# Expert units on the partitions in a mixture of 32, a residual moved ahead of a difference, identity products in an attention stage

## The diff under test

In the mixture the products are turned round: the weights of two experts (128 hidden units) are the stationary operand and 512 tokens the moving one, in 17 chunks for each of eight groups of four tiles. The transposes and the copies behind them go; the hidden units already stand on the partitions for the down products, which run two chunks behind. The routing weights, which are per token and expert, are now transposed on TensorE, copied, written to DRAM and read back repeated over the 64 partitions of each expert, in three blocks of chunks. The ranking is done four tiles at a time, the first within the set-up, and each group of `x` is stored when it is done. Loops over tiles are unrolled. In the encoder the residual moves between the sum and the subtraction. Products of the identity with itself are put into the attention with distances and into the set-up of the mixture; nothing reads them.

```diff
@@ encoder, VectorE
-                def exponent_q(t, j):
+                def largest_q(t):
                     ...
                     nc.vector.tensor_tensor(cc[:, :], dq[:, :], mx[:, :], ALU.add).then_inc(cc_ok, 1)
+
+                def exponent_q(t, j):
                     dve.wait_ge(cc_ok, t + 1)
                     ...
                     if has(1):
-                        exponent_q(t + 1, 1 - j)
+                        largest_q(t + 1)
                     if has(-1):
                         residual(t - 1, 1 - j)
+                    if has(1):
+                        exponent_q(t + 1, 1 - j)
@@
+def keep_clock(nc, k, bank, n):
+    for _ in range(n):
+        nc.tensor.matmul(k.ps[:, bank, 0:P], k.ident[:, :], k.ident[:, :], start=True, stop=True)
@@ attention with distances, TensorE
                     keys_queries(t + 2, j)
+                if has(-1):
+                    keep_clock(nc, k, O_B, 2)
+                elif not has(0):
+                    keep_clock(nc, k, O_B, 3)
+                if has(2):
                     value(t + 2, j)
                     ...
+            keep_clock(nc, k, O_B, 8)
             pe.wait_ge(set_ok, 3)
             run(pe, step)
@@ mixture of 32
+    NV, TURN_AT, LAG = NG * NCH, 10, 2
+    BLOCKS = [(0, 6), (6, 12), (12, NCH)]
...
+        units = [(v, v // NCH, v % NCH) for v in range(NV)]
...
+            def keep(g):
+                sp.wait_ge(ct_ok, g + 1)
+                sp.dma_start(comb_d[:, 512 * g:512 * g + 512], ct[:, :]).then_inc(ct_out, 16)
+                sp.wait_ge(ct_out, 16 * g + 16)
+
+            def spread(g, n):
+                a, b = BLOCKS[n]
+                whole = min(b, NCH - 1)
+                if g:
+                    sp.wait_ge(h_ok, NCH * (g - 1) + b)
+                for two in range(2):
+                    src = pairs[two, a:whole, 512 * g:512 * g + 512]
+                    sp.dma_start(cb[I1 * two:I1 * two + I1, a:whole, :],
+                                 src[None, :, :].to_broadcast([I1, whole - a, 512])).then_inc(back[n], 16)
...
+            def result(a, b, g):
+                sp.wait_ge(x_ok, g + 1)
+                sp.dma_start(by_tile[:, a:b, :], k.x[:, a:b, :]).then_inc(stored, 16)
...
+            def up(v, g, c):
+                rows, b = rows_of(c), GU_B + 2 * (v % 2)
+                if c == 0:
+                    pe.wait_ge(xl_ok, g + 1)
+                if v > 1:
+                    pe.wait_ge(hh_ok, v - 1)
+                pe.nop(nofuse=True)
+                for half, done in ((0, g_mm), (1, u_mm)):
+                    product(nc, ps[0:rows, b + half, :], [wide[:, 2 * half + m, c * P:c * P + rows] for m in range(2)],
+                            [group(m, g) for m in range(2)]).then_inc(done, 1)
+
+            def down(v, g, c):
+                rows = rows_of(c)
+                pe.wait_ge(h_ok, v + 1)
+                if c == 0 and g > 1:
+                    pe.wait_ge(x_ok, g - 1)
+                pe.nop(nofuse=True)
+                for n in range(4):
+                    last = nc.tensor.matmul(ps[:, ACC + g % 2, n * P:n * P + D], hh[0:rows, v % 3, n * P:n * P + P],
+                                            wd[0:rows, c, :], start=c + n == 0, stop=c == NCH - 1 and n == 3)
                 last.then_inc(dn_mm, 1)
...
+            keep_clock(nc, k, ACC + 1, 8)
             for g in range(NG):
+                keep_clock(nc, k, ACC + 1, 1)
...
+            turn_combined(0)
             pe.wait_ge(xf_ok, NG)
+            for v, g, c in units:
+                if v == 1:
+                    pe.wait_ge(sg_sc, 2)
+                up(v, g, c)
+                if v >= LAG:
+                    down(*units[v - LAG])
+                if c == TURN_AT and g < NG - 1:
+                    turn_combined(g + 1)
+            for v, g, c in units[NV - LAG:]:
+                down(v, g, c)
...
+            def silu(v, g, c):
+                act.wait_ge(g_mm, v + 1)
...
+            for v, g, c in units:
+                up(v, g, c)
+                if c == LAG and g:
+                    out(g - 1)
+                if c < 10 and g < NG - 1:
+                    rank(g + 1, c)
+            out(NG - 1)
...
+            def weigh(v, g, c):
+                rows, n = rows_of(c), block_of(c)
+                pool.wait_ge(hh_ok, v + 1)
+                pool.wait_ge(back[n], 16 * (3 if n == len(BLOCKS) - 1 else 2) * (g + 1))
...
+                nc.gpsimd.tensor_tensor(h, h, cb[0:rows, c, :], ALU.mult).then_inc(h_ok, 1)
```

More of the change, by code:

```diff
@@ L2389, in _, with stage_moe1 @@
             run(pool, step)
[L2392 to L2398, removed]
+def stage_moe1(nc, k, bufs, out_dram, comb_d):
+    NX, NG, NCH, RANK_OPS = E1 + 1, T // 4, E1 // 2 + 1, 14
+    NV, TURN_AT, LAG = NG * NCH, 10, 2
+    BLOCKS = [(0, 6), (6, 12), (12, NCH)]
     with ExitStack() as ctx:
@@ L2408, in stage_moe1 @@
         sc = sb("sc", [P, T, E1])
[L2409 to L2415, removed]
+        rest, ms = sb("rest", [P, 4, E1]), sb("ms", [P, 4, E1])
+        gs, gm, top = sb("gs", [P, 4, 8]), sb("gm", [P, 4, 8]), sb("top", [P, 4, 8])
+        tot = sb("tot", [P, 4])
+        gt, eq = sb("gt", [P, 4, 8, 8]), sb("eq", [P, 4, 8, 8])
+        comb, ct, cb = sb("comb", [P, T, NX]), sb("ct", [NX, 512]), sb("cb", [P, NCH, 512])
+        sg, hh = sb("sg", [P, 2, 512]), sb("hh", [P, 3, 512])
         (ln, sh_ok, xv_ok, xa_ok, xt_mm, xf_ok, xh_ok, xl_ok, lg_mm, sg_sc, ones_ok, rk) = [sem(n) for n in (
             "ln sh_ok xv_ok xa_ok xt_mm xf_ok xh_ok xl_ok lg_mm sg_sc ones_ok rk").split()]
-        (xt_ok, gu_mm, sg_ok, hh_raw, hh_ok, tr_mm, tr_ok, dn_mm, cb_ok, x_ok) = [sem(n) for n in (
-            "xt_ok gu_mm sg_ok hh_raw hh_ok tr_mm tr_ok dn_mm cb_ok x_ok").split()]
-        G_B, T_B, ACC = 0, 4, 6
+        (g_mm, u_mm, sg_ok, hh_ok, h_ok, dn_mm, cb_ok, ct_mm, ct_ok, ct_out, x_ok, stored) = [sem(n) for n in (
+            "g_mm u_mm sg_ok hh_ok h_ok dn_mm cb_ok ct_mm ct_ok ct_out x_ok stored").split()]
+        back = [sem(f"back{n}") for n in range(len(BLOCKS))]
+        GU_B, CT_B, ACC = 0, 4, 6
         X_B, L_B = 0, 2
@@ L2424, in stage_moe1, with _ @@
         four = lambda b: ps[:, b, :].rearrange("p (t q) -> p t q", t=4)
+        rows_of = lambda c: P if c < NCH - 1 else I1
+        block_of = lambda c: [n for n, (a, b) in enumerate(BLOCKS) if a <= c < b][0]
+        units = [(v, v // NCH, v % NCH) for v in range(NV)]
         block = ctx.enter_context(nc.Block())
+        @block.sync
+        def _(sp):
+            by_tile = out_dram.rearrange("(t p) d -> p t d", p=P)
+            pairs = comb_d[0:E1, :].rearrange("(c two) n -> two c n", two=2)
+            def keep(g):
[11 more added lines that the diff above has]
+                                 src[None, :, :].to_broadcast([I1, whole - a, 512])).then_inc(back[n], 16)
+                if b > whole:
+                    src = comb_d[E1:NX, 512 * g:512 * g + 512]
+                    sp.dma_start(cb[0:I1, whole, :], src.to_broadcast([I1, 512])).then_inc(back[n], 16)
+            def result(a, b, g):
+                sp.wait_ge(x_ok, g + 1)
+                sp.dma_start(by_tile[:, a:b, :], k.x[:, a:b, :]).then_inc(stored, 16)
+            for g in range(NG):
+                keep(g)
+                for n in range(len(BLOCKS)):
+                    spread(g, n)
+                if g:
+                    result(4 * g - 4, 4 * g, g - 1)
+            result(T - 4, T, NG - 1)
+            sp.wait_ge(stored, 16 * NG)
         @block.tensor
@@ L2436, in route @@
                 last.then_inc(lg_mm, 1)
[L2438 to L2465, removed]
-                last.then_inc(dn_mm, 1)
@@ L2468, in tile, with turn_combined @@
[L2468 to L2482, removed]
+            def turn_combined(g):
+                pe.wait_ge(cb_ok, g + 1)
+                if g:
+                    pe.wait_ge(ct_ok, g)
+                pe.nop(nofuse=True)
+                for n in range(4):
+                    last = nc.tensor.transpose(ps[0:NX, CT_B, n * P:n * P + P], comb[:, 4 * g + n, :], k.ident[:, :])
+                last.then_inc(ct_mm, 1)
@@ new lines, in down @@
+            def down(v, g, c):
[3 more added lines that the diff above has]
+                    pe.wait_ge(x_ok, g - 1)
+                pe.nop(nofuse=True)
+                for n in range(4):
+                    last = nc.tensor.matmul(ps[:, ACC + g % 2, n * P:n * P + D], hh[0:rows, v % 3, n * P:n * P + P],
+                                            wd[0:rows, c, :], start=c + n == 0, stop=c == NCH - 1 and n == 3)
+                last.then_inc(dn_mm, 1)
@@ L2494, in _ @@
             route(NG - 1)
-            pe.wait_ge(xt_ok, 1)
+            turn_combined(0)
             pe.wait_ge(xf_ok, NG)
[L2497 to L2504, removed]
+            for v, g, c in units:
[8 more added lines that the diff above has]
+                down(v, g, c)
         @block.scalar
@@ L2527, in sigmoids, with combined_out @@
```

(207 more changed lines are left out.)

55 lines of the change are left out of this document (2 added, 53 removed).

## The computation

```python
def attention_with_distances(q):                       # 16 heads of 8, per sequence of 32
    qh, kh, vh = proj(q, Wq), proj(q, Wk), proj(q, Wv)
    scores = einsum('bhld,bhsd->bhls', qh, kh) * inv_sqrt_d - slopes * rel
    return einsum('bhls,bhsd->bhld', softmax(scores), vh) @ Wo.T + bo

def mixture_of_32(flat):                               # I = 64, E = 32
    scores = sigmoid(flat @ gate_w.T)
    topk_w, topk_i = _group_topk(scores)               # 4 of 8 groups, then 8 experts
    topk_w = topk_w / clip(topk_w.sum(-1), 1e-12)
    combine = zeros((T, E)).at[arange(T)[:, None], topk_i].add(topk_w)
    for wg, wu, wd, w in experts:                      # all 32, weighted, most by zero
        acc = acc + w[:, None] * ((silu(flat @ wg.T) * (flat @ wu.T)) @ wd.T)
    shared = silu(flat @ shared_gate_w.T) * (flat @ shared_up_w.T) @ shared_down_w.T
    return acc + shared
```

## Where the time went without the edit

| what | value |
|---|---|
| time, median of three runs | 2746.99 us (2746.29 to 2753.16) |
| the profiled execution | 2745.56 us, span 2743.6 us, mean granted clock 0.956 |
| TensorE busy | 2550.0 us, 93% |
| VectorE, ScalarE, GpSimd busy | 1647.3, 1506.5 and 1028.4 us |
| DMA | 132.90 MB, mean 48 GB/s |

### One profiled run, no edit

One profiled execution on the slowest core, in us unless ns is written; L12 is line 12 of the kernel. 1 busy time (PEld: TensorE's weight loads), 2 busy tenths in 40 slices (PEclk: granted clock), 3 DMA queues, 4 the chain that ended last, 5 costly groups with the idle time before them and its releaser, 6 DMA issues. The chain is left out here.

```text
span 2743.6 us, 94744 instructions
## 1 busy us (share of the span) xinstructions
PE 2550.0 (93%) x38959; PEld 2165.7 (79%) x38959; DVE 1647.3 (60%) x3286; ACT 1506.5 (55%) x4047; POOL 1028.4 (37%) x1208
## 2 busy tenths in 40 slices
PE   6999999999988999998589997999999898999998
PEld 5888888888867888876479895777777676999997
DVE  3555555555576666665655545777777565555553
ACT  3555555555466666665544445777777443444443
POOL 2343343343330000003344445666666333344443
PEclk9999999999999999998789998999999796899999
DMA  5322222222161111100100002011010100000001
GB/s 198 125 88 86 86 86 89 95 98 86 37 245 55 38 38 46 38 31 2 56 13 0 0 1 58 23 29 29 23 29 24 51 0 2 1 0 0 0 0 31
DMA packets 41912, 132.90 MB, mean 48 GB/s; under 512 B 5333, under 2 KB 19289, under 8 KB 36953
## 3 DMA queue, kind: packets, MB, share of 16 engines
q1 hardware_dynamic: 41818, 131.56, 14.2%
HBM read 110.58 MB, written 20.97 MB: 48 GB/s over the span
## 5 line engine op out<-in xcount | busy, mean ns | idle before, releaser
L566 POOL TENSOR_TENSOR l_probs<-l_probs,l_rden 128x1024 f32<-128x1024 f32 x128 | 242.4, 1893 | 429.7 <-DVE l_rden L424 429.7
L508 ACT ACTIVATE l_probs<-ps,l_nmax 128x257 f32<-128x257 f32 x512 | 236.3, 474 | 226.2 <-DVE l_nmax L418 226.2
L967 POOL TENSOR_TENSOR l_probs<-l_probs,l_rden 128x1024 f32<-128x1024 f32 x128 | 242.4, 1894 | 171.6 <-DVE l_rden L818 171.6
L418 DVE TENSOR_REDUCE l_nmax<-ps 128x2 f32<-128x514 f32 x256 | 165.4, 687 | 217.4 <-PE ps L303 217.4
L903 ACT ACTIVATE l_probs<-ps,l_nmax 128x257 f32<-128x257 f32 x512 | 236.3, 474 | 59.7 <-DVE l_nmax L812 59.7
L2764 POOL TENSOR_TENSOR m_hh<-m_hh,m_comb_t 128x512 f32<-128x512 f32 (+2 forms) x160 | 143.3, 896 | 224.1 <-DVE m_hh L2690 224.1
L303 PE MATMUL ps<-l_ctxQ,l_q 32*128 32x257 f32 x3072 | 202.6, 392 | 7.1 <-ACT l_probs L508 6.4
L2690 DVE TENSOR_TENSOR m_hh<-ps,m_sg 128x512 f32<-128x512 f32 (+2 forms) x160 | 95.6, 597 | 180.9 <-ACT m_sg L2532 180.7
L812 DVE TENSOR_REDUCE l_nmax<-ps 128x2 f32<-128x514 f32 x256 | 165.5, 688 | 61.2 <-PE ps L704 57.9
L823 DVE COPY l_pT<-ps 128x512 f32<-128x512 f32 x256 | 164.9, 686 | 52.2 <-PE ps L713 48.0
L343 PE MATMUL ps<-l_pT,l_ctxK 128*32 128x128 f32 x6144 | 194.2, 275 | 0.8 <-DVE l_pT L461 0.8
(11 more groups left out here) (372 smaller groups left out, 6734.2 us busy)
## 6 DMA issues: line engine op xcount, KB each, us to landing
l_ctxQ<-in_ctx_q SPq DMA_DIRECT2D x32, 1542.0 KB, 6.5
enc_dash<-kept SPq DMA_DIRECT2D x32, 512.0 KB, 3.3
l_ctxT<-in_ctx_t SPq DMA_DIRECT2D x32, 385.5 KB, 3.3
l_ctxK<-in_ctx_k SPq DMA_DIRECT2D x32, 384.0 KB, 3.1
kept<-enc_va SPq DMA_DIRECT2D x10, 512.0 KB, 3.2
kept<-enc_qsq SPq DMA_DIRECT2D x6, 512.0 KB
kept<-enc_ksq SPq DMA_DIRECT2D x6, 512.0 KB, 2.9
kept<-enc_qfT SPq DMA_DIRECT2D x5, 512.0 KB, 2.9
```

Source lines behind the costliest of these rows:

```text
L418: nc.vector.tensor_reduce(nmax[:, par, 2 * half:2 * half + 2], ps[:, S_B + 2 * half:S_B + 2 * half + 2, 0:NK], AX.X, ALU.max, negate=True) ...
L508: nc.scalar.activation(probs[:, par, hg, :], ps[:, S_B + hg, 0:NK], ACT.Exp, bias=nmax[:, par, hg:hg + 1], accum_out=den[:, par, hg:hg + 1 ...
L566: nc.gpsimd.tensor_tensor(pr, pr, rden[:, b, :, None].to_broadcast([P, HG, NK - 1]), ALU.mult).then_inc(norm_ok, 1)
L967: nc.gpsimd.tensor_tensor(pr, pr, rden[:, b, :, None].to_broadcast([P, HG, K_W]), ALU.mult).then_inc(norm_ok, 1)
```

## On the chip

The edit saved 3.0% of the run time.

The changed kernel takes 2662.86 us (median of four, 2661.88 to 2673.01) against 2746.64 us for the kernel before in the same runs: a ratio of 0.9695, 95% interval 0.9669 to 0.9721, or 84 us less. The forecast was 2675 us, 72 us less.

What follows compares the result with a forecast made beforehand. TensorE was taken to bound all three places. Mixture loop −51, set-up +4, store −5, encoder −16 and distance attention −4 sum to −72 us, giving 2675 us, range 2650 to 2700.

Steps and rivals of the forecast that it cites:

- transposes that TensorE no longer makes: Mixture loop: without transposes of the products, a group of four tiles takes 40.5 us instead of 46.9; −51 us over eight groups.
- The routing weights' way through DRAM: Mixture set-up: only the first group's trip is exposed, against which the first ranking moves into the set-up; +4 us.
- the seven chunks and 16 us: Mixture loop: weights asked for at chunk 10 have seven chunks, about 16 us, to return before a group's first weighting.
- The way to slower that was named: Mixture: returning weights move at only 75 GB/s, a group takes 59 us, the kernel about 2825 us; slower given 0.04.
- The encoder's residual: Encoder: the residual comes ahead of the 1.2 us subtraction, so TensorE's 0.53 us wait per tile goes; −16 us over 31 tiles.
- The identity products: Distance attention: they cost time at the low clock and fill a wait at the high one; −4 us allowed.
- The store: Kernel's end: seven eighths of the one 2 MB store now overlap; −5 us.

## Looking back

### Why the prediction held, and which of its terms were off

**The main cause: transposes that TensorE no longer makes.** The prediction said that TensorE never idles in the mixture, so that what is taken from it is gained: a group of four tiles 40.5 us instead of 46.9, 51 us in all. This was the right cause, and the term was 6 us too small. TensorE is busy 200.00 of 200 us in the loop after as well, and the loop, from first to last down product, went from 372.7 to 315.4 us. With four transposes per chunk put back, and nothing else, the kernel took 2725.67 us, 62.8 us more than the changed kernel; the loop went back to 371.5 us, and a group to 46.9 us. That run rules out that the gain came from the shorter chain of hand-offs, the missing copy or the unrolled loop. A group without them takes 39.6 us and not 40.5, mainly because eight down products were taken from the kernel before at 0.89 us; where gate and up products follow them, and not transposes, they take 0.81 us.

**The routing weights' way through DRAM: the step that missed.** The prediction charged +4 us for the set-up, the way from the attention's last value product to the first down product, because only the first group's trip is exposed and the first ranking moves ahead of it. The set-up got 9.8 us longer. TensorE stood still for 11.6 us ahead of the first down product. With the first group weighted from a tile that was already in SBUF, the kernel took 2652.59 us and the set-up got shorter by 11.9 us, from 45.5 to 33.6, about as it was before (35.7). Sharing the DMA engines with the later blocks is not the reason: with the first block asked for alone its 1.5 MB still took 12.0 us and the kernel 2665.38 us. The transfer itself is slow, and the prediction never set a time for it. The standstill costs more behind itself: in the changed kernel the first chunk after it, at the low clock, took 4.41 us and not 2.28.

What the prediction said of the other groups held: asked for ahead, they caused no wait of GpSimd. It was closer than the seven chunks and 16 us that the prediction gave them: the second group's first block was asked for at 2365.7 us and used at 2379.4, 13.7 us or six chunks later, where the first group's block took 12.9 us. The Trainium skill, in "DMA: Bandwidth & Descriptors", section "Rules for kernel authors", advises to issue a transfer early, compute, and wait for it late; the trace agrees, with one wait of 18.0 us where there was nothing to compute and none in the seven groups where there was. The way to slower that was named, a return at 75 GB/s, did not come: the DMA engines moved 118 GB/s in the loop.

**The encoder's residual: right mechanism, too small.** The prediction took the 0.53 us that TensorE's products waited per tile for the residual, 16 us in 31 tiles. The reorder alone, in the kernel before, took 2722.35 us against 2745.74 us, and the encoder's last output product came at 1234.2 instead of 1255.7 us. The step between tiles went from (1255.7 − 844.5) / 31 = 13.26 to (1233.8 − 843.4) / 31 = 12.59 us, 0.67 us less. The list of waits of the kernel before, 1000 to 1200 us, had the better row, that of the weight loads ahead of the same products:

```profile
PEld ps L1145 <- issue: 11.8, 16, 0.8
```

That is 0.74 us per tile, and in the middle of the loop the step between tiles fell by as much, from 12.86 to 12.14 us. The wait read from the products, 0.53 us, was less than the stall.

**The identity products: the gain came, but it is not shown to be theirs.** The prediction allowed −4 us, from a wait filled at the high clock and a cost at the low one. The attention with distances got 7.2 us shorter, from 162.2 to 155.0 us. But with the encoder's reorder alone, and no identity products, it took 154.1 us, so that the forecast and the table agree here is in part luck. Taking the products out of the changed kernel gave 2670.69 us, 7.8 us more, with overlapping executions (2666.79 to 2679.24 against 2661.88 to 2673.01). At the high clock they are free: two steps of the attention take 8.39 us before (2219.26 to 2227.65) and after (2219.44 to 2227.83). What goes with them in every profile is the clock. In the first 20 us of the stage the granted clock was 0.50 in the three profiles without them, and 0.76 to 0.83 in the five with them; between 40 and 120 us of it 0.62, 0.97 and 0.98 without, and 1.00 in all five with. The stage's first 20 us, third number from the end, with the encoder's reorder alone and in the changed kernel:

```profile
2147.10:2167.10 20.00, 17.17 (x540) 12.78 (x540) 8.17 (x16) 7.16 (x19) 5.81 (x8) 0.50 0.20 81
...
2140.50:2160.50 20.00, 16.80 (x653) 13.57 (x655) 9.63 (x19) 8.70 (x23) 6.68 (x10) 0.83 0.22 86
```

The time follows only in part: without them the stage took 154.1, 162.2 and 170.2 us, with them 154.1 to 155.0 us. In the slowest the granted clock was 0.50 to 0.51, the 1.2 GHz level, in two stretches of 35 and 20 us in which TensorE was at work 98 and 99% of the time. Why the clock falls while TensorE is at work is not settled by these runs, and that the products keep the stage from its slower times is likely but not shown.

What the products in the mixture's set-up give stays open. Behind them TensorE stands still for 11.6 us, and the granted clock is back at 0.50 when the down products begin (2335 to 2345 us):

```profile
2335.00:2345.00 10.00, 4.05 (x14) 3.60 (x15) 0.00 (x0) 0.60 (x1) 3.71 (x3) 0.50 0.87 160
```

The Trainium skill, in "TensorE: Matmul & The Clock Gate", section "Part 1: The HAM clock gate", calls the low rate the resting state, which activity releases. This stretch agrees with it, at 0.50 behind the 11.6 us; the two stretches named above, at 0.50 to 0.51 with TensorE at work 98 and 99% of the time, do not, and there the measurement counts. Without the set-up's products the trace has the set-up 1.2 us longer and the kernel took 2667.92 us, 5 us more; other stages move by as much from run to run.

**The store: as forecast.** −5 us were forecast for storing each group when it is done, and 6.2 us came between the last down product and the end (9.9 to 3.7 us). No run took this apart from the rest.

The gains that came out larger than forecast (by 6, 6, 3 and 1 us) together outweigh the cost that did (by 6 us); so the sum came to −72 where −84 was measured. The misses cancel only in part, and 7 of the 84 us, those of the attention with distances, are not shown to come from the identity products.

### What to carry to other kernels

Where TensorE never idles, choose the operand order in which the product comes out on the partitions that the next product needs, and pay for the smaller operand's trip instead: here 17 transposes per tile went for one small transpose per tile and 4.4 MB of DMA per group that ran beside. Count the first trip by the size of the block that the first instruction needs, as nothing hides it (a smaller first block was not tried), and read a stall of TensorE from the weight loads as well as from the products. For filler products, compare several profiles of the stage with and without them, since one pair shows the luck of the clock as much as their effect.

### What the runs showed of the hardware that was not expected

The first block of routing weights, two requests of 768 KB, took 12.0 us when it was asked for alone, while in the changed kernel one request of 1542 KB into 128 partitions lands in 6.5 us (the page's DMA issues, after):

```profile
l_ctxQ<-in_ctx_q SPq DMA_DIRECT2D x32, 1542.0 KB, 6.5
m_cb<-combined SPq DMA_DIRECT2D x32, 768.0 KB, 13.8
```

The change adds 60190 − 41912 = 18278 packets and 35.45 MB, so about 1.9 KB a packet. Whether the packet's size, the source repeated 64 times or the two halves of the partitions make it slow was not tried.

GpSimd's weighting of a chunk, 128x512 by 128x512, takes 1.30 us, against 1.05 us for the same size with eight weights repeated along 64 columns (the first line below, from the kernel before: total us, mean ns). It is no effect of the returning weights: in the run whose first group is weighted from another tile it is the same (the second line: shortest, median, longest ns):

```profile
L2764 POOL TENSOR_TENSOR m_hh<-m_hh,m_comb_t 128x512 f32<-128x512 f32 x47 | 49.2, 1046 | 79.0 <-DVE m_hh L2690 79.0
...
L2726 POOL TENSOR_TENSOR m_hh<-m_hh,m_wide x17: 1279/1296/1464, 2332.0 to 2366.9; 128x512 f32<-128x512 f32 x16, 64x512 f32<-64x512 f32 x1
```

With 2.28 us to a chunk it stays off the path. Why the full second operand costs more was not tried.
